# A graph network's edge sums: the last pass of each direction cut from 34 tiles to 27

## The diff under test

The last pass of each direction has ENDING = (E + NB * PADS) // P - (PASSES - 1) * TILES = 1659 - 48 * 34 = 27 tiles, where E = 206,250 edges, NB = PASSES = 49, PADS = 127, P = 128 and TILES = 34. 1,659 tiles hold all edges with the most padding that any input can need. On GpSimd and VectorE, and on TensorE for the backward direction, the loops over the passes end one pass earlier and the shorter pass is written out behind them; TensorE's last forward pass stood behind its loop already. The last tile of a short pass raises the semaphores mm_done and added by 8 instead of 1, so that all counts behind it stay as they were.

```diff
--- before.py
+++ after.py
@@ -53,6 +53,8 @@
     assert EP * EC == E and EC + PADS <= LANE and N <= 1 << 13 and D == 256
     assert NB % 7 == 0 and NB % 4 == 1
     assert PASSES * TILES * P >= E + NB * PADS and KEYS >= (PASSES + 1) * TILES
+    ENDING = (E + NB * PADS) // P - (PASSES - 1) * TILES
+    assert HALF < ENDING <= TILES
     SENTINEL = TOP | (NB << 24) | PAD_ROW
     PB = R * D // 512
     PARTS = 21
@@ -321,9 +323,9 @@
             pool.wait_ge(S["hist_chunk"], 2 * (EC // (HIST - 6)))
             g.memset(grow[:, :, D:D + 1], 1.0).then_inc(S["pool_const"], 1)
 
-            def gather(table, i):
-
-                for t in range(TILES):
+            def gather(table, i, tiles=TILES):
+
+                for t in range(tiles):
                     half, s = t // HALF, t % HALF
 
                     pool.wait_ge(S["mm_done"], TILES * i + t + 1)
@@ -339,12 +341,14 @@
             pool.wait_ge(S["pool_const"], 11)
             for a in range(2):
                 pool.wait_ge(stored[a], NB * 16)
-            with pool.Fori(0, PASSES) as i:
+            with pool.Fori(0, PASSES - 1) as i:
                 gather(table_f, i)
+            gather(table_f, PASSES - 1, ENDING)
             for a in range(2):
                 pool.wait_ge(stored[a], 2 * NB * 16)
-            with pool.Fori(PASSES, 2 * PASSES) as i:
+            with pool.Fori(PASSES, 2 * PASSES - 1) as i:
                 gather(table_b, i)
+            gather(table_b, 2 * PASSES - 1, ENDING)
 
             pool.wait_ge(S["mm_done"], 2 * PASSES * TILES + HALF)
             g.memset(ones[:, :], 1.0).then_inc(S["pool_const"], 1)
@@ -853,12 +857,12 @@
                     skip_runtime_bounds_check_because="the block is masked to six bits and clamped to the last one")
                 return blocks
 
-            def add_tile(i, t, blk):
+            def add_tile(i, t, blk, count=1):
 
                 dve.wait_ge(S["mm_done"], TILES * i + t + HALF + 1)
                 dve.wait_ge(S["added"], TILES * i + t + 4)
                 to = acc[:, bass.ds(blk, 1), :].rearrange("p a c -> p (a c)")
-                v.tensor_tensor(to, ring[t % 4][:, 0:D + 1], to, ALU.add).then_inc(S["added"], 1)
+                v.tensor_tensor(to, ring[t % 4][:, 0:D + 1], to, ALU.add).then_inc(S["added"], count)
 
             def self_loop(i, at):
 
@@ -868,13 +872,13 @@
                 dve.wait_ge(S["h_ready"], 2 * i + 2)
                 v.tensor_tensor(hb, hb, bias_bc[:, 2, :], ALU.add).then_inc(S["h_ready"], 1)
 
-            def add_tiles(i, between=None, at=None):
+            def add_tiles(i, between=None, at=None, tiles=TILES):
 
                 for half in range(2):
                     blocks = load_blocks(i, half)
-                    for s in range(HALF):
+                    for s in range(min(HALF, tiles - half * HALF)):
                         t = half * HALF + s
-                        add_tile(i, t, blocks[s])
+                        add_tile(i, t, blocks[s], TILES - t if t == tiles - 1 else 1)
                         if between is not None:
                             between(t)
                         if t == SELF_AT and at is not None:
@@ -913,8 +917,9 @@
             v.memset(h[:, NB - 1, :], 0.0).then_inc(S["held_free"], 1)
             for a in range(2):
                 add_tiles(SPLIT + a, None, RING + a)
-            with dve.Fori(SPLIT + 2, PASSES) as i:
+            with dve.Fori(SPLIT + 2, PASSES - 1) as i:
                 add_tiles(i, None, i)
+            add_tiles(PASSES - 1, None, PASSES - 1, ENDING)
 
             def fold_scales(d):
 
@@ -947,12 +952,17 @@
                 v.tensor_copy(padn[:, 3:4], iota_f[:, 0:1]).then_inc(S["folded"], 1)
 
             dve.wait_ge(S["zeroed"], NB // CHUNK)
-            with dve.Fori(PASSES, 2 * PASSES) as i:
+            def add_backward(i, tiles):
+
                 def bias_on_the_way(t):
                     if t == SELF_AT:
                         fold_bias(0, i - PASSES).then_inc(S["h_ready"], 1)
 
-                add_tiles(i, bias_on_the_way)
+                add_tiles(i, bias_on_the_way, tiles=tiles)
+
+            with dve.Fori(PASSES, 2 * PASSES - 1) as i:
+                add_backward(i, TILES)
+            add_backward(2 * PASSES - 1, ENDING)
 
 
             dve.wait_ge(S["h_ready"], 3 * NB + 1)
@@ -1135,19 +1145,19 @@
             for q in range(4):
                 turn_keys(0, skeys[:, 0, :], q, bank[q])
 
-            def sum_tile(i, t):
+            def sum_tile(i, t, count=1, less=0):
                 half, s = t // HALF, t % HALF
                 if s == 0:
 
                     pe.wait_ge(S["onehots_ready"], 2 * i + half + 1)
 
                 pe.wait_ge(S["added"], TILES * i + t + (3 if t < 2 else 1))
-                pe.wait_ge(gathered[s], 32 * i + 16 * half + 16)
-                te.matmul(ring[t % 4][:, 0:D + 1], onehot[:, half, s, :], grow[:, s, :], start=True, stop=True).then_inc(S["mm_done"], 1)
+                pe.wait_ge(gathered[s], 32 * i + 16 * half + 16 - less)
+                te.matmul(ring[t % 4][:, 0:D + 1], onehot[:, half, s, :], grow[:, s, :], start=True, stop=True).then_inc(S["mm_done"], count)
 
             pe.wait_ge(S["wb_in"], KC * 16)
             pe.wait_ge(S["loop_in"], KC * 16)
-            def forward_pass(i, odd, turn_next):
+            def forward_pass(i, odd, turn_next, tiles=TILES):
 
                 n = i + NB
                 pe.wait_ge(S["xt_ready"], n + 2)
@@ -1162,8 +1172,8 @@
                     if k == TURN_AT and turn_next:
                         turn_block(n + 1, 1 - odd)
                     project_bank(n, k, odd)
-                    for t in range(2 + 4 * k, 2 + 4 * k + 4):
-                        sum_tile(i, t)
+                    for t in range(2 + 4 * k, min(2 + 4 * k + 4, tiles)):
+                        sum_tile(i, t, TILES - t if t == tiles - 1 else 1)
 
             with pe.Fori(0, SPLIT // 2) as j:
                 for a in range(2):
@@ -1179,10 +1189,15 @@
             with pe.Fori(SPLIT // 2, (NB - 1) // 2) as j:
                 for a in range(2):
                     forward_pass(2 * j + a, (a + NB) % 2, True)
-            forward_pass(NB - 1, (2 * NB - 1) % 2, False)
-            with pe.Fori(PASSES, 2 * PASSES) as i:
-                for t in range(TILES):
-                    sum_tile(i, t)
+            forward_pass(NB - 1, (2 * NB - 1) % 2, False, ENDING)
+
+            def backward_pass(i, tiles):
+                for t in range(tiles):
+                    sum_tile(i, t, TILES - t if t == tiles - 1 else 1, 16 if t % HALF >= ENDING - HALF else 0)
+
+            with pe.Fori(PASSES, 2 * PASSES - 1) as i:
+                backward_pass(i, TILES)
+            backward_pass(2 * PASSES - 1, ENDING)
             def router(i, odd):
 
                 pe.wait_ge(S["xt2_ready"], i + 2)
```

## What the kernel has to compute

```python
x = x + gnn(layernorm(x), Wf, Wb, loop_weight, forward_bias, backward_bias, self_bias, src, dst, edge_type)   # x: 6250 x 256

def _typed_pass(feat, W, bias, src_idx, dst_idx, etypes, norm_per_edge, n):
    proj = jnp.einsum('ni,rio->rno', feat, W)          # W: 16 x 256 x 256
    m = proj[etypes, src_idx] + bias
    m = m * norm_per_edge[:, None]
    return segment_sum(m, dst_idx, num_segments=n)

m_forward  = _typed_pass(feat, Wf, forward_bias,  src, dst, etypes, norm_f, n)
m_backward = _typed_pass(feat, Wb, backward_bias, dst, src, etypes, norm_b, n)
s = feat @ loop_weight
return s + s + self_bias + m_forward + m_backward
```

## Baseline

| | us |
|---|---|
| time, median of 3 (5452.42 to 5454.58) | 5453.54 |
| time of the profiled execution | 5452.47 |
| its span | 5450.7 |
| PE busy | 4635.9 (85%) |
| POOL busy | 3213.5 (59%) |
| DVE busy | 2947.4 (54%) |
| ACT busy | 2124.7 (39%) |
| granted TensorE clock, mean | 0.811 |

### Profiler output for the unedited kernel

One profiled execution on the slowest core, in us unless ns is written; L12 is line 12 of the kernel. 1 busy time (PEld: TensorE's weight loads), 2 busy tenths in 40 slices (PEclk: granted clock), 3 DMA queues, 4 the chain that ended last, 5 costly groups with the idle time before them and its releaser, 6 DMA issues.

```text
span 5450.7 us, 70148 instructions
## 1 busy us (share of the span) xinstructions
PE 4635.9 (85%) x11956; PEld 2310.0 (42%) x11956; DVE 2947.4 (54%) x7502; ACT 2124.7 (39%) x4933; POOL 3213.5 (59%) x3350
## 2 busy tenths in 40 slices
PE   5999988787777777777875898999999988998899
PEld 2444434444444444444443333333333333333666
DVE  6899927666566666667434333333333333333552
ACT  2344444444444444444444333333333333332721
POOL 0000027777777777777776777777777777776000
PEclk8999999999999999999998555555555555555899
DMA  5333344444444445444545333333333333335000
GB/s 164 139 151 149 153 170 152 153 148 148 148 155 153 153 155 164 153 155 150 181 159 124 105 105 105 105 105 105 105 105 105 105 105 105 105 105 92 0 27 20
DMA packets 223413, 679.06 MB, mean 125 GB/s; under 512 B 59669, under 2 KB 90963, under 8 KB 198218
## 3 DMA queue, kind: packets, MB, share of 16 engines
q0 software_dynamic: 159936, 436.95, 28.7%
q1 hardware_dynamic: 63370, 241.11, 11.4%
HBM read 463.02 MB, written 214.80 MB: 124 GB/s over the span
## 4 chain that ended last, share of the span: by engine, by line
PE 37%; POOL 26%; DMA 18%; issue 11%; DVE 4%; POOLq 1%; SPq 1%; DVEq 1%; ACT 0%; ACTq 0%
POOL g_mem L335 26%; PE bank L1096 16%; PE bank L1146 14%; DMA g_mem<-table_f,rows_i 13%; DMA g_mem<-table_b,rows_i 4%; PE bank L1231 3%; PE bank L1218 3%; DVE acc_mem L861 1%; POOLq L329 1%; DVEq L851 1%; PE bank L1088 1%; SPq L231 1%; POOLq L334 0%; DVE h_mem L676 0%; DVE h_mem L682 0%
## 5 line engine op out<-in xcount | busy, mean ns | idle before, releaser
L1146 PE MATMUL bank<-g_mem,oh_mem 128*128 128x257 f32 x6664 | 2835.3, 534 | 691.5 <-DMA g_mem<-table_f,rows_i 351.7
L861 DVE TENSOR_TENSOR acc_mem<-bank,acc_mem 128x257 f32 x3332 | 1416.4, 425 | 2073.3 <-PE bank L1146 1800.4
L1146 PEld LDWEIGHTS bank<-g_mem,oh_mem 128*128 128x128 f32 x6664 | 1365.4, 243 | 2274.8 <-DVE acc_mem L861 1457.9
L335 POOL DMA_INDIRECT g_mem<-table_f,rows_i x1666 | 1632.7, 980 | 1135.6 <-DVE loc_f L835 627.7
L335 POOL DMA_INDIRECT g_mem<-table_b,rows_i x1666 | 1578.4, 947 | 529.8 <-issue 464.8
L386 ACT ACTIVATE oh_mem<-iota_f,loc_f 128x128 f32<-128x128 f32 x3332 | 993.8, 387 | 1586.6 <-DVE loc_f L835 1586.6
L1096 PE MATMUL bank<-w_mem,xts 128*128 128x512 f32 x3136 | 1461.9, 606 | 30.9 <-ACT stage L403 19.4
L403 ACT ACTIVATE stage<-bank 128x512 f32<-128x512 f32 x784 | 461.8, 594 | 1367.2 <-PE bank L1096 1343.9
L1096 PEld LDWEIGHTS bank<-w_mem,xts 128*128 128x128 f32 x3136 | 601.7, 195 | 603.6 <-issue 549.5
L389 ACT ACTIVATE oh_mem<-oh_mem 128x2176 f32<-128x2176 f32 x196 | 395.4, 2017 | 6.2
L682 DVE TENSOR_TENSOR h_mem<-h_mem 128x256 f32<-128x256 f32 x904 | 320.9, 419 | 0.0
(11 more groups left out here) (175 smaller groups left out, 1194.8 us busy)
## 6 DMA issues: line engine op xcount, KB each, us to landing
table_f<-stage SPq DMA_DIRECT2D x98, 1024.0 KB, 3.8
table_b<-stage SPq DMA_DIRECT2D x98, 1024.0 KB, 4.5
g_mem<-table_f,rows_i POOLq DMA_INDIRECT x1666, 2.8
g_mem<-table_b,rows_i POOLq DMA_INDIRECT x1666, 2.7
out<-h_mem SPq DMA_DIRECT2D x48, 128.0 KB, 1.7
h_mem<-in_x SPq DMA_DIRECT2D x1, 4352.0 KB
w_mem<-in_wf SPq DMA_DIRECT2D x2, 2048.0 KB, 25.3
w_mem<-in_wb SPq DMA_DIRECT2D x2, 2048.0 KB, 13.6
```

The source lines that it names most:

```text
L335: g.indirect_dma_start(grow[:, s, 0:D], None, table, bass.IndirectOffsetOnAxis(rows_i[:, half, s:s + 1], 0)).then_inc(gathered[s], 16)
L861: v.tensor_tensor(to, ring[t % 4][:, 0:D + 1], to, ALU.add).then_inc(S["added"], 1)
L1146: te.matmul(ring[t % 4][:, 0:D + 1], onehot[:, half, s, :], grow[:, s, :], start=True, stop=True).then_inc(S["mm_done"], 1)
```

## Timing with the edit

Change in run time: -0.37%.

| | before | after |
|---|---|---|
| time, median of 6 (us) | 5453.91 | 5433.11 |
| lowest to highest | 5451.58 to 5454.89 | 5429.04 to 5435.45 |
| ratio, 95% interval | | 0.9963 (0.9952 to 0.9974) |
| profiled execution, its span | 5452.47, 5450.7 | 5432.44, 5430.7 |
| granted TensorE clock, mean | 0.811 | 0.813 |

The change made the kernel 20.8 us faster, 0.37% (0.26% to 0.48%). The forecast was 5439.5 us, 5433 to 5447.

A forecast was written before the change was run, and what follows sets the result against it. The prediction took gathers issued by GpSimd, one per 1.25 us, to set the pace, with slow one-row gathers in the last pass: 5453.5 - 11.2 - 4.5 + 1.5 = 5439.3, say 5439.5 us, range 5433 to 5447.

The forecast's parts named there:

- Backward passes: End of the last backward pass: last tile multiplied at 5026.04 in place of 5037.25, all on the chain, 11.2 us less.
- 30 sentinels: Last pass: some 1,636 of 1,666 tiles hold anything, so the last 30 are sentinels.
- The 58 GB/s: In 5000 to 5050 us: DMA engines busy 72% while moving only 58 GB/s, read as slow gathering of one row.
- Change of direction: From last forward pass to backward gathers: earlier last projection 2.2 us, shorter store 1 us, no stall 1.3 us; 4.5 us gained.
- the last of them start 2.2 us earlier: Last bank's projection at the forward end: start at about 2924.1 behind tile 26, not 2926.32 behind tile 29.
- the way from there to the first backward gather: Last projection to first backward gather, 10.7 us: the store meets fewer slow gathers, 1 us less.
- GpSimd's stall behind VectorE's fold of the sums: Early backward gathers: GpSimd's one stall behind the fold, 1.65 us in place of 0.30, goes; 1.3 us gained.
- the earlier end of the sums: Forward end: sums end some 9 us earlier, but backward gathers wait for the store of the last projected bank.
- Written-out code: Entering written-out code on GpSimd and VectorE in each direction: 1.5 us lost, an estimate with no row behind it.
- The strongest way to the other side: Fetching new straight-line code while GpSimd sets the pace: two passes cost 10 us each in stalls, about 5458 us.
- the reason for slow tiles: Sentinel tiles of the last pass: gathering one row over and over is slow, about 1.6 us a tile, and TensorE waits.

## Looking back

### Why the prediction was right

**Main cause.** The last 27 of the 34 tiles of each direction's last pass are sentinels, and their gathers stand on the chain at the end of each direction; the change drops 7 of them a direction, and the kernel took 20.8 us less (5453.9 to 5433.1). Their gathers read one and the same table row 128 times over, and that makes them slow: with the sentinels spread over 256 rows, 34 tiles kept, the kernel took 5431.4 us in place of 5460.3, 28.9 us less, and the DMA share of the last backward pass fell from 0.88 to 0.34. With spread sentinels the same cut was worth 14.8 us (5431.4 to 5416.6). So about 14.8 us of the gain is that 14 tiles are not gathered at all, and some 6 us that they are not gathered slowly; the 6 us are a difference of two differences, each uncertain by some us, but the traces show 2.8 us of them at the backward end alone.

**Backward passes, forecast 11.2 us: right.** It was read from the distance of tiles 27 and 34 in the trace before. With the backward cut alone the kernel took 5450.8 us against 5461.4, 10.6 us less, and in the traces of the whole change it is 11.75 us: 7 slots of 1.25 us on GpSimd and 2.8 to 3 us of queued slow gathers behind the last one. To read the gain from GpSimd's spacing alone would have given 8.75 us. The count behind it was a little off, 30 sentinels for 27, which changes nothing, as 7 are dropped. The 58 GB/s that the forecast read in 5000 to 5050 us include 12 us behind the last product; from 4990 to 5038 us the DMA engines were 88% busy at 78 GB/s, which is still slow.

**Change of direction, forecast 4.5 us: its steps were there, the size was half.** In each forward pass TensorE also projects eight banks of table_b. The forecast had the last of them start 2.2 us earlier, the way from there to the first backward gather 1 us shorter, and GpSimd's stall behind VectorE's fold of the sums gone, 1.3 us. With the forward cut alone the kernel took 5452.0 us against 5461.4, 9.4 us less. In that run's trace the 22nd backward gather, from which on GpSimd never waits, came 8.0 us earlier behind the start of the last forward pass. By the same steps: the last bank starts 2.7 us earlier; from its start to the first backward gather it takes 8.4 us in place of 10.7, 2.3 us less, as no sentinel gathers are left when the last store runs (it lands after 4.3 us in place of 6.9); and the first 22 backward gathers take 27.3 us in place of 30.3, 3.0 us less. The last was mis-sized because I counted only the stall of GpSimd behind the fold. The other 1.7 us is that fewer gathers are issued slowly: 10 of the first 21 spacings were 1.46 us or more before, beside the stall, and 3 after.

The forecast also said that the earlier end of the sums does not count, because the gathers wait for the last store of table_b. Before the change it was the sums that counted. In all four traces with 34 forward tiles the 22nd backward gather starts 30.8 to 30.9 us behind the start of the fold (2936.47 and 2967.32 before), whether the first gather came 0.1 us ahead of the fold or 1.4 us behind it: what arrives last is the path from the last forward product through the fold. With the forward cut the fold starts 9.9 us earlier, GpSimd no longer stalls, and the 22nd gather follows from the first, that is from the store. The earlier store is worth its 8.0 us because the sums end earlier still.

**Written-out code, forecast as a loss of 1.5 us: not seen.** With both last passes written out but 34 tiles long the kernel took 5462.0 us against 5461.4, a ratio of 1.0000 (0.9991 to 1.0009). A loss of 1.5 us cannot be told from that by time, but GpSimd issues across the end of its loop at its usual spacing of 1.25 us in both directions. The strongest way to the other side, 10 us of stalls a direction, did not come.

**The sum.** 11.2 + 4.5 - 1.5 = 14.2 us were forecast against 20.8. The forward term was 3.5 to 5 us too small and the loss up to 1.5 us too large; both erred the same way. The time, 5433.11 us, lay inside the low end of the range, 5433, by 0.1 us, with an interval of 6 us either way: that it fell inside and not outside is luck. What I named as the reason for slow tiles was right, but I took its effect only at the two ends. Within the last forward pass it held TensorE back between the banks as well: 7.2 us from bank to bank from the third to the last, against 5.0 with spread sentinels. With them the fold and the 22nd backward gather came 15 us earlier, and that is where most of the larger gain of spreading lies.

### What to carry to other kernels

Padding that is masked out later still has to be fetched, and if all of it points at one row it costs more than real data: spread it over many rows, or don't fetch it, and look at the DMA share against GB/s where the padding lies. When work is cut from a loop that one engine paces, take the gain as slots of that engine plus the queue that stands behind its last instruction, and at a change of stage follow every path into the next stage (here last product, store, first gather; and last sum, fold, first products) to see which arrives last before the cut and which after it. Writing out the last pass of a hardware loop cost nothing that these runs could see.

### What the runs showed of the hardware

- Gathers of 128 rows of 1 KB, all the same row, kept the 16 DMA engines 88% busy at 78 GB/s; over 256 rows they needed 34% at 102 GB/s. A tile came every 1.6 us in place of 1.25 (11.2 us for the last 7); in the kernel before they landed up to 14 us behind their issue in the backward direction and 17.7 us in the forward one, against 2.7 to 2.8 us for a gather with no queue.
- GpSimd issues a gather in 0.95 us in the steady state, but in 1.15 to 1.28 us for many of those issued while VectorE folds the sums (the 18 gathers of 2937 to 2961 us before have a median of 1.16 us, the 16 of 2932 to 2952 after one of 0.95). The Trainium skill (GPSIMD Engine Reference, "Specifications") says that GpSimd's SBUF interface is shared with VectorE and contends with its instructions that have two SBUF inputs; the fold is of that kind, and the traces agree as far as the slow issues lie beside it. Overlap with the fold is not all of it: the slow ones are 7 to 10 of the first 21 in the four kernels with 34 forward tiles and 3 to 5 in the three with 27, though the fold runs beside some 16 gathers in these too. Why that is stays open.
- The spacing of the backward gathers differs from one execution to another: 1.2504 us before (2055.66 us for 1,644 spacings), 1.2505 in the run with the forward cut alone, and 1.2535 in the run with 34 written-out tiles (2060.68 us). That is 5 us of the time with no gap anywhere. Its cause was not looked for; it belongs to the spread of the times, and makes a single profiled run a poor measure of a few us.
